# Swish as one ScalarE function in a gated linear recurrence on one Trainium2 core

**Profiler page.** How to read it: one execution, slowest core, us unless ns; L and a number is a source line. 1 busy time by engine, 2 the same in 40 slices (tenths; PEclk the granted TensorE clock), 3 DMA queues, 4 the chain that set the end, 5 groups by cost and what they waited for, 6 DMA issues and landing times. The chain is left out here.

```text
span 1006.7 us, 18245 instructions
## 1 busy us (share of the span) xinstructions
PE 972.1 (97%) x7342; PEld 816.5 (81%) x7350; DVE 610.7 (61%) x1193; ACT 488.5 (49%) x633; POOL 263.0 (26%) x258
## 2 busy tenths in 40 slices
PE   9999999999999999999999999977899999999996
PEld 7888788888788888788888787654589999999995
DVE  6517895556895567886454885787852112455552
ACT  3211885171886055786151787578621102455551
POOL 2203830002830001840000850688400101111100
PEclk9999999999999999999999999999999999999998
DMA  8294861524761615771431778300079949699930
GB/s 292 71 190 86 178 151 48 209 88 122 176 163 49 274 42 177 173 188 49 160 101 42 176 161 298 125 1 1 33 266 380 373 157 341 218 381 351 345 100 13
DMA packets 77596, 169.92 MB, mean 169 GB/s; under 512 B 6472, under 2 KB 17608, under 8 KB 72384
## 3 DMA queue, kind: packets, MB, share of 16 engines
q1 hardware_dynamic: 75392, 163.87, 53.1%
q0 software_dynamic: 2112, 4.80, 2.0%
HBM read 119.01 MB, written 16.10 MB: 134 GB/s over the span
## 5 line engine op out<-in xcount | busy, mean ns | idle before, releaser
L995 POOL CAST stack<-kT 128x2048 fp32r<-128x2048 f32 x32 | 62.9, 1981 | 381.3 <-ACT kT L850 373.9
L712 DVE CUSTOM_DVE_ANT_0 prob<-psum,biasmap,top 128x512 f32<-128x512 f32 x192 | 144.2, 751 | 15.5 <-PE psum L482 7.0
L894 ACT ACTIVATE prob<-prob,top 128x2048 f32<-128x2048 f32 x64 | 128.6, 2010 | 37.7 <-DVE top L712 37.7
L2352 PE MATMUL psum<-xT,wring 128*128 128x128 f32 (+3 forms) x1024 | 134.0, 291 | 0.4 <-ACT xT L2706 0.4
L502 PE MATMUL psum<-ident,prob 128*128 128x128 f32 x1024 | 130.8, 274 | 1.3 <-ACT probT L902 1.3
L2352 PEld LDWEIGHTS psum<-xT,wring 128*128 128x128 f32 x1024 | 130.4, 191 | 1.8 <-ACT xT L2706 0.7
L502 PEld LDWEIGHTS psum<-ident,prob 128*128 128x128 f32 x1024 | 116.7, 140 | 16.0 <-issue 4.4
L850 ACT COPY kT<-psum 128x512 f32<-128x512 f32 x64 | 37.3, 585 | 189.1 <-PE psum L414 189.0
L429 PE MATMUL psum<-wv_hi,ctx_part 128*128 128x512 f32 x256 | 99.9, 390 | 0.1
L431 PE MATMUL psum<-wv_hi,ctx_part 128*128 128x512 f32 x256 | 99.6, 389 | 0.0
L430 PE MATMUL psum<-wv_lo,ctx_part 128*128 128x512 f32 x256 | 99.6, 389 | 0.0
(11 more groups left out here) (285 smaller groups left out, 1789.8 us busy)
## 6 DMA issues: line engine op xcount, KB each, us to landing
wring<-in_w SPq DMA_DIRECT2D x64, 1024.0 KB, 8.5
ctx_raw<-in_ctx_t SPq DMA_DIRECT2D x15, 1024.0 KB, 6.2
stack<-stack SPq DMA_DIRECT2D x32, 256.0 KB, 4.7
early_stack<-early_stack SPq DMA_DIRECT2D x28, 256.0 KB, 4.0
prob<-in_w_gate_t SPq DMA_DIRECT2D x1, 5632.0 KB, 17.1
stack<-key_stack SPq DMA_DIRECT2D x20, 256.0 KB, 4.0
query_stacks<-prob SPq DMA_DIRECT2D x16, 256.0 KB, 5.4
qstack<-query_stacks SPq DMA_DIRECT2D x16, 256.0 KB, 5.2
```

Of the source, the lines that this page charges most:

```text
L712: dve.tensor_tensor_reduce(prob[:, slot, keys], psum[:, scores.of[n, j, c], :], biasmap[:, keys], 1.0, top[:, h, (c + 1) % 2:(c + 1) % 2 + ...
L894: act.activation(prob[:, slot, :], prob[:, slot, :], ACT.Exp, bias=top[:, h, 1:2], scale=-1.0, accum_out=top[:, h, 2:3]).then_inc(*raised. ...
L2352: mm = pe.matmul(psum[:, w, 0:width], wring[piece][:, k, h % 4 * P:(h % 4 + 1) * P], xT[:, q % 2, k, 0:width], start=(k == 0), stop=(k == ...
```

**Old kernel.**

| | before |
|---|---|
| median of three runs | 1007.76 us |
| profiled execution, its own time | 1008.51 us |
| its span in the profile | 1006.7 us |
| TensorE (PE) busy | 972.1 us, 97% |
| VectorE (DVE) busy | 610.7 us, 61% |
| ScalarE (ACT) busy | 488.5 us, 49% |
| GpSimd (POOL) busy | 263.0 us, 26% |
| granted TensorE clock, mean | 0.996 |

**Computes.**

```python
def swish(x):
    return x * jax.nn.sigmoid(x)

i = bitlinear(x, w_i)
f = jax.nn.sigmoid(bitlinear(x, w_f))
f = lower_bound + (1.0 - lower_bound) * f
i = swish(i) * (1.0 - f)
o = hgrn_scan(i, f)                      # h = f_t * h + i_t over the tokens
g = bitlinear(x, w_g)
o = rmsnorm(o, g_norm_w) * swish(g)
o = bitlinear(o, w_o)
residual = o + residual
h = rmsnorm(residual, mlp_norm_w)
y = bitlinear(h, w_gate)
gate, y = jnp.split(y, 2, axis=-1)
z = bitlinear(swish(gate) * y, w_down)   # inner width 1408
return residual + z
```

**Patch.** ScalarE's Silu replaces the sigmoid for input, gate rows and upper products, and the product that followed each is gone. The forget value becomes 0.5 + 0.5 tanh(x/2), with the halves folded into the two per-channel columns that GpSimd multiplies and adds. The order of what remains on each engine is the same.

```diff
             def prepare():
                 dve.wait_ge(*small_in.at("lower"))
-                dve.tensor_scalar(lower[:, 1, :], lower[:, 0, :], -1.0, 1.0, ALU.mult, ALU.add)
+                dve.tensor_scalar(lower[:, 1, :], lower[:, 0, :], -0.5, 0.5, ALU.mult, ALU.add).then_inc(*own.made())
+                dve.wait_ge(*own.last())
+                dve.tensor_scalar(lower[:, 0, :], lower[:, 0, :], 0.5, 0.5, ALU.mult, ALU.add)
...
             def recur(b):
-                dve.wait_ge(*bounded.at("f", b))
-                dve.wait_ge(*bounded.at("i", b))
+                dve.wait_ge(*bounded.at(b))
+                dve.wait_ge(*fi_shaped.at("i", b))
...
-            def swish_gate(b):
-                dve.wait_ge(*g_sigmoid.at(b))
-                dve.scalar_tensor_tensor(gate_rows[:, b, :], psum[:, eight.of["g", b], :], tok[:, 0, b:b + 1],
-                                         gate_rows[:, b, :], ALU.mult, ALU.mult).then_inc(*g_swished.made(b))
...
-            def swish_up(b, i):
-                lo, count = GROUPS[i]
-                part = z[:, b, lo:lo + count]
-                dve.wait_ge(*up_sigmoid.at(b, i))
-                dve.scalar_tensor_tensor(part, psum[:, eight.of["gate", b, i], 0:count], tok[:, 2, b:b + 1], part,
-                                         ALU.mult, ALU.mult).then_inc(*up_swished.made(b, i))
...
-            def load_sigmoid():
-                act.activation(up[:, 0:1], magic[:, 1:2], ACT.Sigmoid).then_inc(*scalar_own.made())
-
-            def sigmoid(mat, b):
-                dst, at = {"f": (1, 1), "i": (2, 0)}[mat]
-                act.wait_ge(*fi_scaled.at(mat, b))
-                act.activation(scan[:, dst, b, :], scan[:, at, b, :], ACT.Sigmoid).then_inc(*fi_sigmoid.made(mat, b))
-
-            def sigmoid_gate(b):
+            def load_silu():
+                act.activation(up[:, 0:1], magic[:, 1:2], ACT.Silu).then_inc(*scalar_own.made())
+
+            def shape_forget(b):
+                act.wait_ge(*fi_scaled.at("f", b))
+                act.activation(scan[:, 1, b, :], scan[:, 1, b, :], ACT.Tanh, scale=0.5).then_inc(
+                    *fi_shaped.made("f", b))
+
+            def swish_input(b):
+                act.wait_ge(*fi_scaled.at("i", b))
+                act.activation(scan[:, 0, b, :], scan[:, 0, b, :], ACT.Silu).then_inc(*fi_shaped.made("i", b))
+
+            def swish_gate(b):
                 act.wait_ge(*g_done.at(b))
-                act.activation(gate_rows[:, b, :], psum[:, eight.of["g", b], :], ACT.Sigmoid,
-                               scale=tok[:, 0, b:b + 1]).then_inc(*g_sigmoid.made(b))
-
-            def sigmoid_up(b, i):
+                act.activation(gate_rows[:, b, :], psum[:, eight.of["g", b], :], ACT.Silu,
+                               scale=tok[:, 0, b:b + 1]).then_inc(*g_swished.made(b))
+
+            def swish_up(b, i):
                 lo, count = GROUPS[i]
                 act.wait_ge(*up_done.at(b, i))
-                act.activation(z[:, b, lo:lo + count], psum[:, eight.of["gate", b, i], 0:count], ACT.Sigmoid,
-                               scale=tok[:, 2, b:b + 1]).then_inc(*up_sigmoid.made(b, i))
+                act.activation(z[:, b, lo:lo + count], psum[:, eight.of["gate", b, i], 0:count], ACT.Silu,
+                               scale=tok[:, 2, b:b + 1]).then_inc(*up_swished.made(b, i))
...
             def bound(b):
-                pool.wait_ge(*fi_sigmoid.at("f", b))
+                pool.wait_ge(*fi_shaped.at("f", b))
                 for c in range(DT):
                     span = scan[:, 1, b, c * P:(c + 1) * P]
                     bounding = pool.tensor_scalar(span, span, lower[:, 1, c:c + 1], lower[:, 0, c:c + 1], ALU.mult,
                                                   ALU.add)
-                bounding.then_inc(*bounded.made("f", b))
-
-            def swish_input(b):
-                pool.wait_ge(*fi_sigmoid.at("i", b))
-                pool.tensor_tensor(scan[:, 0, b, :], scan[:, 0, b, :], scan[:, 2, b, :],
-                                   ALU.mult).then_inc(*bounded.made("i", b))
+                bounding.then_inc(*bounded.made(b))
```

More of the change, by code:

```diff
@@ L1214, in perceiver_block @@
         UP_DONE = ((0, 0), (0, 1), (0, 2), (1, 0), (1, 1), (1, 2), (2, 0), (2, 1), (2, 2), (3, 0), (3, 1), (3, 2))
-        UP_SIGMOID = ((0, 0), (0, 1), (0, 2), (1, 0), (1, 1), (1, 2), (2, 0), (2, 1), (2, 2), (3, 0), (3, 1), (3, 2))
         UP_SWISHED = ((0, 0), (0, 1), (0, 2), (1, 0), (1, 1), (1, 2), (2, 0), (2, 1), (2, 2), (3, 0), (3, 1), (3, 2))
@@ L1229, in perceiver_block @@
         fi_order = [(mat, b) for b in tokens for mat in "fi"]
-        fi_done, fi_scaled, fi_sigmoid, bounded = (events(name, fi_order) for name in
-                                                   ("fi_done", "fi_scaled", "fi_sigmoid", "bounded"))
+        fi_done, fi_scaled, fi_shaped = (events(name, fi_order) for name in ("fi_done", "fi_scaled", "fi_shaped"))
+        bounded = events("bounded", tokens)
         scanned, state_turned = events("scanned", tokens), events("state_turned", tokens)
-        g_done, g_sigmoid, g_swished, g_gained = (events(name, tokens) for name in
-                                                  ("g_done", "g_sigmoid", "g_swished", "g_gained"))
+        g_done, g_swished, g_gained = (events(name, tokens) for name in ("g_done", "g_swished", "g_gained"))
         o_done, o_added, residual, x1_joined = (events(name, tokens) for name in
                                                 ("o_done", "o_added", "residual", "x1_joined"))
-        up_done, up_sigmoid, up_swished, up_gated_v = (events(name, order) for name, order in (
-            ("up_done", UP_DONE), ("up_sigmoid", UP_SIGMOID), ("up_swished", UP_SWISHED), ("up_gated_v", UP_GATED)))
+        up_done, up_swished, up_gated_v = (events(name, order) for name, order in (
+            ("up_done", UP_DONE), ("up_swished", UP_SWISHED), ("up_gated_v", UP_GATED)))
         up_copied, up_gated_g = events("up_copied", tokens), events("up_gated_g", tokens)
@@ L1641, in vector_recurrence @@
             finish(last)
-            swish_gate(0)
             scale("f", 1)
@@ L1645, in vector_recurrence @@
             scale("i", 1)
-            swish_gate(1)
             add_attention(3)
@@ L1654, in vector_recurrence @@
             factor("o", 0)
-            swish_gate(2)
             scale("i", 2)
@@ L1670, in vector_recurrence @@
             add_output(1)
-            swish_gate(3)
             recur(3)
             factor("o", 2)
-            swish_up(0, 0)
             peak("m", 1, mlp_gained.at(1))
             gate_up(0, 0)
-            swish_up(0, 1)
             factor("m", 1)
@@ L1681, in vector_recurrence @@
             add_output(2)
-            swish_up(0, 2)
             gate_up(0, 2)
@@ L1686, in vector_recurrence @@
             peak("m", 2, mlp_gained.at(2))
-            swish_up(1, 0)
             gate_up(1, 0)
             factor("m", 2)
-            swish_up(1, 1)
-            swish_up(1, 2)
             factor("z", 0)
@@ L1698, in vector_recurrence @@
             factor("z", 1)
-            swish_up(2, 0)
             gate_up(2, 0)
@@ L1703, in vector_recurrence @@
             measure_x2(0)
-            swish_up(2, 1)
-            swish_up(2, 2)
             normalise_x2(0)
@@ L1709, in vector_recurrence @@
             peak_z(2)
-            swish_up(3, 0)
             gate_up(3, 0)
-            swish_up(3, 1)
             factor("z", 2)
-            swish_up(3, 2)
             gate_up(3, 2)
@@ L1824, in scalar_recurrence @@
             raise_head(last, QUAD - 1)
-            load_sigmoid()
+            load_silu()
             move_tail(24)
@@ L1845, in scalar_recurrence @@
             round_rows("a", 2)
[L1846 to L1851, removed]
+            shape_forget(0)
+            swish_input(0)
+            swish_gate(0)
+            shape_forget(1)
+            swish_gate(1)
+            swish_input(1)
             copy_quantum(2)
@@ L1855, in scalar_recurrence @@
             square_centred(3)
-            sigmoid_gate(2)
+            swish_gate(2)
             square_gated(0)
@@ L1859, in scalar_recurrence @@
             square_state(1)
-            sigmoid("f", 2)
+            shape_forget(2)
             round_rows("o", 0)
-            sigmoid("i", 2)
+            swish_input(2)
             copy_whole("o", 0)
@@ L1870, in scalar_recurrence @@
             round_rows("o", 1)
-            sigmoid("f", 3)
+            shape_forget(3)
             square_state(2)
@@ L1874, in scalar_recurrence @@
             round_rows("m", 0)
-            sigmoid("i", 3)
-            sigmoid_gate(3)
+            swish_input(3)
+            swish_gate(3)
             copy_whole("m", 0)
@@ L1880, in scalar_recurrence @@
             square_gained(1)
-            sigmoid_up(0, 0)
+            swish_up(0, 0)
             copy_up(0)
             round_rows("o", 2)
-            sigmoid_up(0, 1)
+            swish_up(0, 1)
             square_state(3)
```

(24 more changed lines are left out.)

**After the run.** About level: a run takes 0.34% less time than it did.

| | before | changed |
|---|---|---|
| median, 14 executions each | 1008.17 us | 1005.41 us |
| range | 1006.81 to 1011.63 | 1004.79 to 1005.88 |
| ratio of times | | 0.9966, 95% interval 0.9955 to 0.9976 |
| span of the profiled execution | 1006.7 us | 1003.4 us |
| VectorE, GpSimd busy | 610.7, 263.0 us | 599.4, 258.3 us |

The change made the kernel faster by 0.34% (3.4 us by the ratio, 2.8 us between the medians). The spread also shrank, from 4.8 to 1.1 us.

What follows compares the result with a forecast made beforehand. It took latency of a pipeline of four in-order engines to bound 645 to 735 us. Chain products of 5.0, 2.4 and two of about 0.7 us made 8.8; two thirds, 5.8, off 1007.8 gave 1002.0 us, range 998.5 to 1005.2.

Steps and rivals of the forecast that it cites:

- no engine is the limit alone: Between 645 and 735 us, latency of a pipeline of four in-order engines sets the time; TensorE idles.
- Silu and Tanh last as long as Sigmoid: On ScalarE, whose count of operations stays, the new functions were taken to cost the same time per operation.
- what the recurrence saves reaches the end through the routing: The expert stage starts from the routing that this stage ends with, so savings should reach the end.
- GpSimd's 5.0 us: GpSimd's products on the chain of waits, 645 to 735 us: 5.5% of 90 us.
- the upper products 2.4: Upper swishes on the chain of waits, 645 to 735 us: 2.7%, 2.4 us.
- the gate rows 1.4: Two gate swishes on the chain of waits, 645 to 735 us, about 0.7 us each.
- two thirds: Share of 8.8 us expected back, 5.8 us, as ScalarE (685 to 700 us) and TensorE (700 to 715) are busy.
- The rival that did not come: Silu and Tanh share no table: eight more loads, 10.3 us on ScalarE's queue, 1012.3 us; slower given 0.04.

**Why the prediction was right, and where it was mis-sized.**

**The direction and the mechanism.** It was forecast that no engine is the limit alone, so that products taken off the chain of waits from engine to engine shorten the time, that Silu and Tanh last as long as Sigmoid, and that what the recurrence saves reaches the end through the routing. The runs bear this out for GpSimd's input products and VectorE's gate-row products, and not for the upper products. Silu took 624 ns and Tanh 620 where Sigmoid took 623; the first expert product came 3.5 us earlier and the last scatter 3.3 us; and with passes of the same shape, which leave the values as they are, put back in all twenty places the kernel took 1007.74 us again, ratio to the kernel before 0.9996 (0.9987 to 1.0005).

**The size.** The forecast was 1002.0 us, a gain of 5.8 us; the median was 1005.41 us, and the ratio 0.9966 (0.9955 to 0.9976) is a gain of 3.4 us, 1004.3 us from the 1007.76 that the forecast started from. That is inside its range of 998.5 to 1005.2, near the upper edge; the median itself lies 0.2 us above that edge. Luck has a part in this: the path gave 2.6 us, or 0.26%, and the rest of the 0.34% came from TensorE's clock, which the forecast didn't consider. The step that was mis-sized is the sum: it added the products that the chain of waits names (GpSimd's 5.0 us, the upper products 2.4, the gate rows 1.4) and took two thirds of 8.8.

- The upper products, counted with 2.4 us, were worth nothing that shows. With four GpSimd and four gate-row passes put back the last residual sum was 2.45 us late, and with the twelve upper passes as well, 2.43; the clock fell at the same places in both traces, and the ratios to the kernel before were 0.9997 and 0.9996. The chain named them at 693 and 706 us, but it names one way to the end; with the products gone VectorE waits longer for GpSimd (idle before its reciprocals rose from 5.1 to 8.7 us between 655 and 705 us).
- The input and gate products, counted with 6.4 us, were worth 2.6 together on the path, and up to the first gated rows they are not additive. Up to the turn of the first gated rows GpSimd's passes alone delayed the kernel by 0.38 us, VectorE's alone by 0.01, both together by 1.21, and the old products by 1.76. Each alone finds slack, VectorE's all of it and GpSimd's a part; together they close a loop: scan waits for GpSimd's product, gate rows wait behind the scan, GpSimd waits for the gate rows. The passes of batches 0 and 1 carry it, 1.21 us from there to the first expert product; those of batches 2 and 3 add 0.44 to 0.51. The times of the whole kernel do not show that the two kinds are not additive: by the ratios GpSimd's passes alone took back 1.5 us of the 3.4 gained, VectorE's sixteen alone 1.1, and all twenty 3.0, each uncertain by about 1 us. The loop's price rests on the traces, one execution of each kernel (two of GpSimd's passes alone).

**Main cause of the measured outcome.** The larger part, about 2.6 of the 3.3 to 3.5 us between the two traces, is what the input and gate products cost on the path, above all through the loop between GpSimd's and VectorE's in-order lists, most of it in the first 17 us. With seven more filler matmuls the kernel before ran without a clock fall there (one trace), and its first expert product came 2.63 us later than in the changed kernel. In traces with no clock fall up to the first expert product, the four passes of batches 0 and 1 (two on each engine) cost 1.21 us and those of batches 2 and 3 0.51; the remaining 0.9 of the 2.6 is as much as GpSimd's four passes are shorter than the products (1.04 against 1.27 us each); that this is the reason was not shown. The other part, 1.0 us in the traces, is TensorE's clock, which the forecast did not see: in the kernel before it fell to 0.50 from 735 us for 3 us, twelve fillers took 2.71 us instead of 1.58 and the first gather product 5.93 instead of 5.47.

**The clock is part of the gain, and its cause stays open.** Of 34 executions of the kernel before in one set, 19 had a mean granted clock below 0.998, with a median of 1009.16 us; the 15 others had 1007.60. Of the changed kernel's 14 only two were below, and the twelve others had 1005.30. At the upper clock the gain is thus about 2.3 us, close to the path's 2.6. The two kernels are from different sets, and in the two other sets the kernel before took 1007.86 and 1007.98 us at the upper clock, so the figure is good to a few tenths. The rest of the 3.4 us goes with fewer falls. The kernel with the eight passes back shows the split most: 1006.73 us in four executions at 0.998 or more, 1009.23 in the eight below. With GpSimd's four passes alone it doesn't show: 1006.55 us in the nine executions below, 1006.73 in the two others, so that not every fall costs time. Why fewer falls come after the change is not shown. More fillers in the gaps from 717 to 734 us of the kernel before left the median at 1008.15 us.

**The two thirds.** The forecast's reason for its discount was that ScalarE and TensorE were nearly full behind 685 us. Most of the lead, 2.0 us, was made before 667 us, ahead of that stretch, and from there to 695 us it grew by only 0.6. What held it there is not shown: in the changed kernel ScalarE is busy 13.16 and GpSimd 13.05 of 15 us from 685 to 700 us. Moving four residual joins from GpSimd to VectorE did not settle it: that kernel took 1007.59 us, with a mean granted clock below 0.998 in nine of eleven executions.

**The rival that did not come.** Had Silu and Tanh needed different tables, the alternation between them would have cost eight more loads. In the recurrence of the changed kernel one load of 1.28 us serves Silu, Tanh, Square, Identity and Copy. The Trainium skill, page "ScalarE: Activation LUTs", section "What ACT_TABLE_LOAD costs", gives about 1283 ns for a load; the trace's 1283 ns agrees.

**What to carry to other kernels.**

Don't add up the rows that a chain of waits names: ask for each, with it gone, what its successor waits for next, and look for loops in which two in-order lists wait for each other, since there the products of two engines can cost more together than each alone adds up to (1.21 against 0.39 us here). Where a stage is bound by latency, compare executions at the same mean granted clock before reading differences of a few tenths of a per cent, because a change of timing alone can bring clock falls or take them away. To price a removed operation, put it back with neutral arithmetic, each engine's share alone and then together.

**What the runs showed of the hardware.**

- A fall of TensorE's granted clock to 0.50 for about 3 us cost 0.9 us where the chain went through fillers and the gather product (93.68 us from the attention product to the first expert product in the kernel before, 92.79 without a fall in the same kernel with seven more fillers). With a longer one, 728 to 735 us, in the kernel with GpSimd's four passes back, the first expert product came 1.1 us later than without (1.86 against 0.72 us late, two traces); the times of that kernel's executions, 1006.55 us below a mean granted clock of 0.998 and 1006.73 at or above it, show no such cost.
- A one-column GpSimd operation took 0.75 us instead of 0.19. In the changed kernel it began at 655.12 us, while VectorE's scalar_tensor_tensor with two SBUF tensors ran from 655.07 to 655.82:

```profile
655.07 0.75 DVE L1512 SCALAR_TENSOR_TENSOR work<-x,meanvar,gains 128x512 f32<-128x512 f32 x1
655.12 0.75 POOL L1948 TENSOR_SCALAR col<-meanvar 128x1 f32<-128x1 f32 x1 [0.21 <-DVE meanvar L1508]
```

  In the kernel before the same GpSimd operation (L1972 there) started later, at 657.77 us, and took 0.19. The Trainium skill, page "SBUF — State Buffer", section "Who interferes with whom", says that a VectorE instruction with two SBUF inputs contends with a GpSimd instruction that reads SBUF; the trace agrees, 0.75 against 0.19 us. GpSimd's lead over the kernel before was 2.59 us at the start of this operation and 2.03 at the start of the next, so 0.56 us of what the removed products freed was given back in this way.
